# Linear attention in one block: token weights on the key side, queries in pairs on VectorE, LayerNorm and router inputs per chunk

## The edit

In `features()` ScalarE takes each tile's key exponential with the maximum of each token as the bias, so that each token's row is off by a factor of its own. A single block, `attention()`, replaces `context()`, `attend()`, `layernorm("f1")` and the part of `moe()` that turns and stores rows. A vector kw[token] = exp(its maximum - the maximum of all) sets the keys right: ScalarE multiplies hx by it, and VectorE's sum of keys has it as a scalar operand. The constant of the keys is brought in through the sum of h and through ksum; that of the queries is added by ScalarE, four tiles at a time. VectorE multiplies queries by ksum and reduces them for two tiles at once; GpSimd has no part in it. Each chunk's residual, LayerNorm, logits and rows are issued between the tiles of later chunks, by step numbers in an unrolled program. `moe()` is handed logits and rows; it no longer waits for GpSimd's two memsets before the routing.

```diff
+        class ChunkNorm:
...
+            def mean(self, pe, c):
+                pe.matmul(bank(self.mean_bank(c)), mean_w[:], x[:, c * CH:(c + 1) * CH],
+                          start=True, stop=True).then_inc(self.mean_ready, 1)
+            def centre(self, dve, c):
+                dve.wait_ge(self.mean_ready, c + 1)
+                if c >= self.ring:
+                    dve.wait_ge(self.h_ready, c - self.ring + 1)
+                dve.tensor_tensor(self.xc[:, c % self.ring, :], x[:, c * CH:(c + 1) * CH], bank(self.mean_bank(c)),
+                                  ALU.subtract).then_inc(self.centred, 1)
...
+            def root(self, act, c):
+                s = self.sq[:, c % self.ring, :]
+                act.wait_ge(self.var_ready, c + 1)
+                act.activation(s, bank(self.var_bank(c)), ACT.Ln, bias=ln_eps[:]).then_inc(self.log_ready, 1)
+                act.wait_ge(self.log_ready, c + 1)
+                act.activation(s, s, ACT.Exp, scale=-0.5).then_inc(self.rstd_ready, 1)
+            def norm(self, dve, c):
+                k = c % self.ring
+                dve.wait_ge(self.rstd_ready, c + 1)
+                dve.tensor_tensor(self.xc[:, k, :], self.xc[:, k, :], self.sq[:, k, :],
+                                  ALU.mult).then_inc(self.normed, 1)
...
+        class RowsOut:
...
+            def take_rows(self, act, c):
+                act.wait_ge(self.rows_psum, c + 1)
+                if c >= self.ring:
+                    act.wait_ge(self.rows_stored[c - self.ring], 16)
+                act.activation(self.rows[:, c % self.ring].rearrange("p t d -> p (t d)"), bank(self.rows_bank(c)),
+                               ACT.Copy).then_inc(self.rows_ready, 1)
...
+            def store(self, sp, c):
+                sp.wait_ge(self.rows_ready, c + 1)
+                sp.dma_start(self.dram[c * CH:(c + 1) * CH].rearrange("(t p) d -> p t d", p=P),
+                             self.rows[:, c % self.ring]).then_inc(self.rows_stored[c], 16)
...
-                    dve.wait_ge(padded, 2)
-                    psl = PS[:, 0:NT * NE].rearrange("p (t e) -> p t e", e=NE)
+                    if given:
+                        dve.wait_ge(given.logit_ready, NC)
+                    psl = lg[:] if given else PS[:, 0:NT * NE].rearrange("p (t e) -> p t e", e=NE)
                     if with_bias:
                         step(dve.tensor_tensor(lg[:], psl, rb[:].unsqueeze(1).broadcast_to([P, NT, NE]), ALU.add))
-                    else:
+                    elif not given:
                         step(dve.tensor_copy(lg[:], psl))
                     left = lg
...
                             if t > 0 or follows:
+                                k_exponential(c * TPC + (t - 1))
                                 q_exponential(c * TPC + (t - 1))
...
-                        dve.tensor_reduce(kmax[:, ds(k1, 1)], bank(DD[0][t % 2]), axis=AX.X, op=ALU.max)
+                        dve.tensor_reduce(kneg_t[:, ds(k1, 1)], bank(DD[0][t % 2]), axis=AX.X, op=ALU.max,
+                                          negate=True).then_inc(k_max, 1)
-        def context():
...
-        def attend():
...
+        def attention():
...
+                G = FE // P
+                RG, RS, RQ, RT = 4, 4, 3, 4
...
+                MEAN_BANK, VAR_BANK, ROWS_BANK, O_BANK, Q_BANK = 0, 1, 2, 3, 5
+                norm = ChunkNorm("f1", 1, 3, 4, ctx, lambda c: MEAN_BANK, lambda c: VAR_BANK)
+                out_rows = RowsOut("f1", 1, ctx, norm, lambda c: ROWS_BANK,
+                                   lambda c: ROWS_BANK if c < NC - 1 else Q_BANK)
...
+                LAST = 3 * TPC + 17
+                def chunk_at(s, first):
+                    c, r = divmod(s - first, TPC)
+                    return c if r == 0 and 0 <= c < NC else None
+                ADD, MEAN, CENTRE, SQUARE, VAR, ROOT, NORM, MOD, TURN, ROWS, LOGIT, TAKE = (
+                    5, 6, 7, 8, 9, 10, 11, 12, 13, 14, 15, 16)
+                @block.sync
+                def _(sp):
+                    for c in range(NC):
+                        out_rows.store(sp, c)
+                    for done in out_rows.rows_stored:
+                        sp.wait_ge(done, 16)
...
                 @block.vector
                 def _(dve):
...
+                    dve.wait_ge(kw_ready, 1)
+                    for t in range(NT):
+                        i = t % 2
+                        if t < 2:
+                            dve.tensor_scalar(kacc[:, i, :], fk[:, t, :], kw[:, t:t + 1], None,
+                                              ALU.mult).then_inc(kacc_step, 1)
+                        else:
+                            dve.wait_ge(kacc_step, t - 1)
+                            dve.scalar_tensor_tensor(kacc[:, i, :], fk[:, t, :], kw[:, t:t + 1], kacc[:, i, :],
+                                                     ALU.mult, ALU.add).then_inc(kacc_step, 1)
...
+                    def weigh(k):
+                        if k == 0:
+                            dve.wait_ge(ks_ready, 1)
+                        if k >= 2:
+                            dve.wait_ge(den_ready, k - 1)
+                        dve.wait_ge(fq_ready, 2 * k // TPC + 1)
+                        dve.tensor_tensor(qk[:, 2 * k % RG:2 * k % RG + 2, :], fq[:, 2 * k:2 * k + 2, :],
+                                          ksum[:].unsqueeze(1).broadcast_to([P, 2, FE]),
+                                          ALU.mult).then_inc(qk_ready, 1)
+                    def total(k):
+                        dve.wait_ge(qk_ready, k + 1)
+                        dve.tensor_reduce(den[:, k % 2, 0, :], heads(qk[:, 2 * k % RG:2 * k % RG + 2, :]
+                                                                     .rearrange("p a f -> p (a f)")),
+                                          axis=AX.X, op=ALU.add).then_inc(den_ready, 1)
+                    def invert(k):
+                        dve.wait_ge(den_ready, k + 1)
+                        dve.reciprocal(den[:, k % 2, 1, :], den[:, k % 2, 0, :]).then_inc(den_inverse, 1)
+                    def scaled(t):
+                        dve.wait_ge(den_inverse, t // 2 + 1)
+                        if t >= RS:
+                            dve.wait_ge(qt_psum, t - RS + 1)
+                        dve.tensor_tensor(heads(qs[:, t % RS, :]), heads(fq[:, t, :]),
+                                          wide_m(den[:, t // 2 % 2, 1, t % 2 * NH:(t % 2 + 1) * NH]),
+                                          ALU.mult).then_inc(qs_ready, 1)
                     def add_x(c):
+                        dve.wait_ge(o1_ready, c + 1)
+                        dve.wait_ge(x1_biased, 1)
+                        xc = x[:, c * CH:(c + 1) * CH]
+                        dve.scalar_tensor_tensor(xc, bank(O_BANK + c % 2), mod[:, 1, 2:3], xc,
+                                                 ALU.mult, ALU.add).then_inc(x1_added, 1)
+                    weigh(0)
+                    total(0)
+                    invert(0)
+                    for s in range(LAST):
+                        if s < NT:
+                            if s % 2 == 0 and s + 2 < NT:
+                                weigh(s // 2 + 1)
+                            scaled(s)
+                            if s % 2 == 0 and s + 2 < NT:
+                                total(s // 2 + 1)
+                            if s % 2 == 1 and s + 1 < NT:
+                                invert(s // 2 + 1)
+                        if chunk_at(s, ADD) is not None:
+                            add_x(chunk_at(s, ADD))
+                        if chunk_at(s, CENTRE) is not None:
+                            norm.centre(dve, chunk_at(s, CENTRE))
+                        if chunk_at(s, NORM) is not None:
+                            norm.norm(dve, chunk_at(s, NORM))
                 @block.tensor
                 def _(pe):
...
+                    for t in range(NT):
+                        pe.wait_ge(hxw_ready, t + 1)
+                        mm = pe.matmul(bank(GT_BANK), hx[:, t, :], fk[:, t, :], start=(t == 0), stop=(t == NT - 1))
+                    mm.then_inc(gt_psum, 1)
+                    pe.wait_ge(kacc_step, NT)
+                    for i in range(2):
+                        mm = pe.matmul(bank(KS_BANK), ones[:], kacc[:, i, :], start=(i == 0), stop=(i == 1))
+                    mm.then_inc(ks_psum, 1)
...
+                    def turn(t):
+                        pe.wait_ge(qs_ready, t + 1)
+                        if t >= RQ:
+                            pe.wait_ge(qt_ready, t - RQ + 1)
+                        for g in range(G):
+                            mm = pe.transpose(bank(Q_BANK + t % RQ)[:, g * P:(g + 1) * P],
+                                              qs[:, t % RS, g * P:(g + 1) * P], ident[:])
+                        mm.then_inc(qt_psum, 1)
+                    def project(t):
+                        c, i = divmod(t, TPC)
+                        pe.wait_ge(qt_ready, t + 1)
+                        if t == 0:
```

(144 more changed lines are left out.)

238 lines of the change are left out of this document (105 added, 133 removed).

## The program it belongs to

```python
# layer 1; sa, ca, ga, sb, cb, gb are vectors of 128 from a small product
h = layernorm(x) * (1 + ca) + sa
q, k, v = h @ Wq, h @ Wk, h @ Wv            # 16 heads of 64
def softmax_kernel(data, P, is_query):      # M = 32 features
    dn, ratio = 64 ** -0.25, 32 ** -0.5
    dd = (dn * data) @ P.T
    diag = sum(data * data) / 2 * dn * dn
    mx = max over features if is_query else max(dd) over everything
    return ratio * (exp(dd - diag - mx) + 1e-4)
qp, kp = softmax_kernel(q, P, True), softmax_kernel(k, P, False)
D_inv = 1 / einsum('nm,m->n', qp, kp.sum(tokens))
out = einsum('me,nm,n->ne', kp.T @ v, qp, D_inv)
x = x + ga * (out @ Wo + bo)
h = layernorm(x) * (1 + cb) + sb
x = x + gb * moe(h)    # router 8 experts, top 2, silu(h @ w_gate) * (h @ w_up) @ w_down
```

## The kernel as it stood

| what | value |
|---|---|
| measured time, median of 3 | 819.8 us |
| time of the profiled execution | 816.63 us |
| its span in the profile | 814.8 us |
| busy over the span | PE 70%, DVE 65%, POOL 58%, ACT 42%, weight load 42% |
| from 567 to 595 us (`context()`, loop) | DVE 24.82, PE 20.47, POOL 12.07, ACT 10.31 us busy of 28.00; granted clock 0.86 |
| from 607 to 641 us (`attend()`, tiles) | DVE 30.67, POOL 24.29, PE 23.31, ACT 10.85 us busy of 34.00; clock 0.80 |
| from 641 to 667 us (rest of `attend()`, LayerNorm, logits) | PE 18.35, ACT 14.64, DVE 6.89, POOL 0.56 us busy of 26.00; clock 0.87 |

### One profiled run, no edit

How to read it: one execution, slowest core, us unless ns; L and a number is a source line. 1 busy time by engine, 2 the same in 40 slices (tenths; PEclk the granted TensorE clock), 3 DMA queues, 4 the chain that set the end, 5 groups by cost and what they waited for, 6 DMA issues and landing times. The chain is left out here.

```text
span 814.8 us, 8406 instructions
## 1 busy us (share of the span) xinstructions
PE 570.1 (70%) x2142; PEld 342.4 (42%) x2142; DVE 533.3 (65%) x875; ACT 341.1 (42%) x575; POOL 474.1 (58%) x371
## 2 busy tenths in 40 slices
PE   6680477767677776199999368996758761877772
PEld 3220122222222225167777236884234351666661
DVE  3665999999999953734443346998949536333333
ACT  5766544343444425133333264665403461222332
POOL 2155699897988960247776125774428102577770
PEclk9895789999999996589999588998887975899995
DMA  3000545323353317511111404000000010111115
GB/s 119 4 6 3 130 105 117 99 91 116 103 112 97 102 47 216 179 33 53 53 53 46 113 2 155 1 0 0 0 1 0 0 47 19 36 52 50 49 47 164
DMA packets 43974, 53.39 MB, mean 66 GB/s; under 512 B 6304, under 2 KB 28896, under 8 KB 43552
## 3 DMA queue, kind: packets, MB, share of 16 engines
q1 hardware_dynamic: 38944, 42.70, 18.8%
q0 software_dynamic: 4992, 10.23, 4.2%
HBM read 44.39 MB, written 8.52 MB: 65 GB/s over the span
## 5 line engine op out<-in xcount | busy, mean ns | idle before, releaser
L971 PE MATMUL PS<-prod,ident 128*128 128x512 f32 x256 | 135.2, 659 | 37.3 <-POOL prod L1036 32.9
L1036 POOL TENSOR_TENSOR prod<-st,cs 128x1024 f32<-128x1024 f32 x64 | 148.9, 2347 | 17.4 <-DVE st L1075 17.4
L1075 DVE TENSOR_TENSOR_SCAN st<-PS,st,db 128x512 f32<-128x512 f32 x128 | 155.3, 1261 | 0.0
L1007 ACT ACTIVATE PS<-delta,a_neg 128x512 f32<-128x512 f32 x128 | 88.0, 691 | 113.9 <-DVE st L1075 113.9
L429 POOL DMA_INDIRECT xb_f<-h_rows_f,src_f x78 | 75.5, 968 | 61.8 <-DVE src_f L524 38.6
L340 PE MATMUL PS<-expert_w,xt_f 128*128 x312 | 104.5, 460 | 0.0
L437 POOL DMA_INDIRECT y_rows_f<-ob_f,dest_f x78 | 76.9, 986 | 46.1 <-DVE ob_f L551 26.8
L971 PEld LDWEIGHTS PS<-prod,ident 128*128 128x128 f32 x256 | 50.3, 206 | 98.3 <-POOL prod L1036 51.0
L546 DVE TENSOR_TENSOR hid_f<-sg_f,PS 128x352 f32<-128x352 f32 (+1 forms) x78 | 36.8, 471 | 74.2 <-PE PS L340 59.6
L398 ACT ACTIVATE sg_f<-PS 128x352 f32<-128x352 f32 (+1 forms) x78 | 33.0, 423 | 116.6 <-PE PS L340 116.6
L340 PEld LDWEIGHTS PS<-expert_w,xt_f 128*128 128x128 f32 x312 | 56.1, 200 | 15.1 <-issue 1.6
(11 more groups left out here) (254 smaller groups left out, 1041.7 us busy)
## 6 DMA issues: line engine op xcount, KB each, us to landing
cs<-bc_rows SPq DMA_DIRECT2D x64, 256.0 KB, 3.5
bb<-bc_rows SPq DMA_DIRECT2D x20, 256.0 KB, 4.3
yb_f<-y_rows_f SPq DMA_DIRECT2D x16, 256.0 KB, 4.9
expert_w<-in_w SPq DMA_DIRECT2D x2, 1408.0 KB, 7.9
expert_w<-in_w SPq DMA_DIRECT2D x4, 512.0 KB, 9.4
h_rows_f<-rows_f SPq DMA_DIRECT2D x8, 256.0 KB, 2.5
expert_w<-in_w SPq DMA_DIRECT2D x2, 1024.0 KB, 6.0
xb_f<-h_rows_f,src_f POOLq DMA_INDIRECT x78, 2.5
```

Of the source, the lines that this page charges most:

```text
L971: mm = pe.matmul(bank(Y_BANK + j), ident[:], prod[:, n % RP, j, :], start=(n == 0), stop=(n == NS - 1))
L1007: act.activation(bank(DA_BANK + (n % RA) * HV + j), delta[:, j, c * CH:(c + 1) * CH], ACT.Exp, scale=a_neg[:, j, n:n + 1]).then_inc(da_rea ...
L1036: pool.tensor_tensor(prod[:, n % RP], st[:, n], cs[:, n % RC, :].unsqueeze(1).broadcast_to([P, HV, CH]), ALU.mult).then_inc(prod_ready, 1)
L1075: dve.tensor_tensor_scan(st[:, n, j, :], bank(DA_BANK + (n % RA) * HV + j), db[:, n % RB, j, :], initial=st[:, n, j, CH - 1:CH], op0=ALU.m ...
```

## Expected

The prediction took a chain to bound the kernel: VectorE's key loop, its query loop, then a serial tail. Terms 14 - 7 + 7 = 14 us off 819.8 gave 806 us, range 797 to 817.

## Timing with the edit

Change in run time: -2.4%.

The changed kernel takes 798.99 us (median of 4, 798.26 to 800.9), the kernel before 819.29 us (median of 4) beside it: ratio 0.9755, 95% interval 0.9726 to 0.9783, so 20.3 us less. The profiled execution took 798.74 us, its span is 796.9 us.

The account below looks back on a forecast made before the run.

Parts of the forecast that it names:

- query loop: First to last scaled tile: VectorE now pays for the multiply, about 4 us a pair, 37 us in all; 7 us lost.
- the serial stretch between the features and the first scaled query tile: Before the query loop: TensorE's products bound it, first tile scaled near 596 us instead of 610.17; 14 us saved.
- GpSimd's part in the old key loop: Key loop before: VectorE and GpSimd work side by side, every second key pass takes 1.50 us; no separate saving stated.
- The tail: Last scaled tile to the routing: only the last chunk is left, about 21 us instead of 27.8; 7 us saved.
- The feared reversal: Query loop: TensorE paces it at 3.5 us a tile or more, about 56 us, kernel 826 us; slower had 0.09.
- The key exponential: Features stage: it fits into ScalarE's waits, so nothing is lost there.

## Review

### Why the prediction was right, and where it wasn't

The prediction was 806 us, 797 to 817, with 0.84 for faster; the kernel took 799.0 us. The direction held and the time lies in the range, 2 us from its lower end; the gain of 20.3 us is larger than the 14 forecast. By its own terms the forecast adds up to 13: a query loop of 37 us against 29 gives back 8 us, not the 7 that the sum has.

**Main cause.** The gain comes from the serial stretch between the features and the first scaled query tile, which fell from 42.6 to 28.1 us, 14.5 us less; 14 were predicted. By the traces it has three parts: 7.8 us from the new key side, which leaves VectorE so little to do there that TensorE sets the pace; about 4 us from VectorE starting on the queries without waiting for cwo; and 2.5 us from fewer copies out of PSUM between them. The first two were undone one at a time. With the keys handled as before inside the new block (VectorE's constant passes, sum split with GpSimd) the first scaled tile came 7.8 us later and the kernel took 804.5 us, 5.5 more. With VectorE's first query multiply held until cwo and the biased x were ready, it came 5.9 us later and the kernel took 804.9 us, 5.9 more. That wait is longer than the old block boundary was, since the pass that biases x did not stand there; read from the traces, the multiply now follows the context product's copies at once (595.19 to 595.23 us) where it came 5.0 us behind them (602.07 to 607.05), and the way from the multiply to the first scaled tile is 0.7 us longer, which leaves about 4 us for the early start. The third part is those copies themselves: four of 64x128 take 1.01 us where sixteen of 64x32 took 3.49, 2.5 us less; this was not run apart. In the new form TensorE runs its 32 passes over the key features in 16.1 us without a gap and VectorE waits for it; the prediction had about 15 us for them, about 5 for what follows and the first multiply 24.4 us behind the keys' maximum, and it came after 24.2.

**GpSimd's part in the old key loop.** The prediction noted that VectorE and GpSimd work side by side and that every second key pass takes 1.50 us, and gave that no price. Moving GpSimd's adds to VectorE in the kernel before, with no work saved, took a pair of tiles from 3.01 to 2.55 us and the kernel from 819.7 to 817.0 us. So a part of the old loop, 0.46 us a pair, was VectorE waiting for GpSimd's passes.

**The query loop was mis-sized.** The prediction gave back 7 us here: about 4 us a pair, ten chunk operations and some waits, 37 us from the first scaled tile to the last, against 29 before. It measured 30.5 us, 1.6 more than before. A pair takes 3.67 us, since passes of an engine overlap a little in their starts (a 1.16 us pass is followed 1.08 us later). Only six chunk operations lie before the last scaled tile, not ten; the others are behind it. The multiply's 8.4 us were paid back by scaling passes of 0.68 us instead of 1.10, shorter reductions and reciprocals. At 6.5 us (37 against 30.5) this is the largest error of the forecast, and the gain was too small by it.

**VectorE alone is not a cause.** With the multiply put back on GpSimd, still in pairs, the kernel took 799.45 us. Scaling passes then stretch up to 2.47 us while GpSimd works, the loop takes 32.2 us instead of 30.5, and the first tile is scaled 1.9 us sooner: the two cancel.

**The tail: right size, wrong reason.** From the last scaled tile to the router I predicted 21 us, because only the last chunk would be left, and it measured 19.9, from 27.8. More than the last chunk was left: the third chunk's centring starts at 633.58 us, 4.0 us after the last scaled tile. And with LayerNorm, logits and rows taken out of the loop into blocks of their own this tail is 21.5 us, and the kernel 795.0 us, 4.0 faster than the changed one. Of the 7.9 us saved in the tail only about 1.5 come from interleaving as it was built. The version with separate blocks shows by its trace where most of the other 6.3 lie. The last residual add ends 4.8 us and not 8.5 us after the last scaled tile starts, because projection goes by tile, not by chunk, and no scaled copy of ScalarE's stands between: 3.7 us. Before, ScalarE also loaded a table between the logarithm and the exponential (1.28 us), and the router's first step waited 0.6 us for two memsets; neither is there now. These terms were read in traces and not run apart.

```profile
655.03 0.69 ACT L176 ACTIVATE sq_f<-PS,ln_eps 128x512 f32<-128x512 f32 x1 [0.17 <-PE PS L149]
655.74 1.28 ACT L181 ACT_TABLE_LOAD   x1
657.03 1.67 ACT L181 ACTIVATE sq_f<-sq_f 128x512 f32<-128x512 f32 x3
```

These lines are ScalarE's timeline of the kernel before. The load is gone because of a line of the change that its description leaves out: at the start of the features stage ScalarE is told to load the set `natural_log_exp_and_others`. In the changed kernel's timeline:

```profile
492.52 1.28 ACT L1419 ACT_TABLE_LOAD   x1 [1.04 <-PEq L112]
```

The Trainium skill, page "ScalarE: Activation LUTs", section "Table sets: the hidden batching unit", puts logarithm and exponential in this one common set, needing one load. The changed kernel's trace agrees, as its next load comes at 667.48 us, behind the tail; the kernel before didn't ask for this set, and its trace has a load ahead of the logarithms and one ahead of the exponentials.

**What interleaving costs.** Its passes and waits in VectorE's loop cost 3.3 us (30.5 against 27.2), more than the 1.5 us that it saves behind it. In the tail the last tile's projection stands behind other chunks' work on TensorE, so that the last add starts 7.1 us after the last scaled tile instead of 4.1. The block's end also waits for the last store of rows, which the prediction had in its 21 us; without that wait the kernel took 796.6 us, 2.4 us less, and its tail 17.9 us. From the first scaled tile to the router the three forms take 50.4 us (interleaved), 48.4 (interleaved, without the wait) and 48.7 (blocks of their own). So interleaving by itself came out even here, and the wait made it a loss; the 1.6 us between the times of the last two, 796.6 and 795.0 us, show in no stretch of their traces, whose spans are 793.5 and 793.4 us.

**The feared reversal didn't come.** The prediction's way to a slower kernel was TensorE pacing the loop at 3.5 us a tile; the loop took 2.0 us a tile. TensorE was busy 24.8 of the 30.5 us at a mean granted clock of 0.88, between the two levels of 1.2 and 2.4 GHz, and VectorE busy 29.3 of them:

```profile
599.09:629.60 30.51, 24.84 (x164) 21.10 (x165) 29.27 (x42) 11.92 (x20) 0.00 (x0) 0.88 0.00 1
```

The columns are the stretch, its length, busy us of PE, weight load, DVE, ACT, POOL, the clock, DMA share and GB/s. A tile's projection in pieces of 128 columns took 1.92 us at the loop's start and then 1.06 us; before, in pieces of 512 columns, it was 1.91 and then 1.02 us. The extra weight loads (165 in this stretch, 82 in that of the kernel before) cost next to nothing here.

The key exponential did all but fit into ScalarE's waits: from the start of the features stage to the keys' maximum it is 78.3 us instead of 77.7, where the prediction had nothing lost.

### What to carry to other kernels

Look first for a stretch where engines take turns at a block boundary or behind a constant that another engine, or algebra, can bring in later; here undoing the new key side cost 5.5 us and undoing the early start of the query loop 5.9 us, of 20.3. Price an interleaving by what it adds to the pacing engine's program and by what it puts ahead of the last dependent step, not by the length of the tail alone: if the tail's stages pipeline over chunks anyway, it can come out even, as here. A block should not wait at its end for a store that only a later step needs: here that cost 2.4 us.

### What the runs showed of the hardware

Beside a GpSimd pass, a pass of VectorE with two operands in SBUF didn't slow down by a share, it waited: a scaling of 0.68 us issued within a GpSimd pass took 2.46 us and ended 0.5 us after it, while a reduction, with one operand, kept its 1.21 us with GpSimd busy beside it. A tensor_scalar pass of 0.42 us took 1.50 us beside GpSimd's add of 1.27 us. The Trainium skill, page "SBUF — State Buffer", section "Who interferes with whom", says that a VectorE instruction with two inputs in SBUF contends with a GpSimd instruction that reads there, that one in a mode that uses both ports does so too, that whichever was issued first holds the shared ports for its whole length while the other is fully blocked, and that reductions on trn2 don't contend; these rows agree. I had seen the stretch in the trace of before, but not that it goes up to the full length of GpSimd's pass, which made pairs on GpSimd stretch single passes more than single tiles had (2.47 against 1.48 us at most).
